# Triangular inverse of a gated delta rule in 64/34 diagonal blocks on quarters of TensorE

**Profiler page.** How to read it: one execution, slowest core, us unless ns; L and a number is a source line. 1 busy time by engine, 2 the same in 40 slices (tenths; PEclk the granted TensorE clock), 3 DMA queues, 4 the chain that set the end, 5 groups by cost and what they waited for, 6 DMA issues and landing times.

```text
span 7244.3 us, 182898 instructions
## 1 busy us (share of the span) xinstructions
PE 6865.3 (95%) x58114; PEld 6015.0 (83%) x58114; DVE 5442.9 (75%) x16029; ACT 3506.4 (48%) x10370; POOL 2910.1 (40%) x8196
## 2 busy tenths in 40 slices
PE   4999999999999999999999999999999999999998
PEld 3888888888888888888888888888888888888887
DVE  3877777777777777777777777777777777777775
ACT  2544544545445445455454454454554544444543
POOL 1444443434444344444344443444343444444442
PEclk7999999999999999999999999999999999999998
DMA  2222222222222222222222222222222222222221
GB/s 63 50 51 57 52 50 55 50 55 49 55 51 52 51 57 52 50 58 48 55 52 52 50 52 50 58 52 50 56 49 56 52 52 51 52 50 58 52 47 37
DMA packets 1278518, 378.42 MB, mean 52 GB/s; under 512 B 1236794, under 2 KB 1250004, under 8 KB 1277238
## 3 DMA queue, kind: packets, MB, share of 16 engines
q1 hardware_dynamic: 1277622, 366.40, 24.5%
HBM read 225.96 MB, written 140.31 MB: 51 GB/s over the span
## 4 chain that ended last, share of the span: by engine, by line
PE 86%; DMA 8%; issue 3%; DVE 1%; ACT 1%; SPq 1%; POOL 0%; ACTq 0%; DVEq 0%; POOLq 0%
PE bank L525 38%; PE bank L454 10%; PE bank L620 6%; PE bank L421 5%; PE bank L465 5%; DMA xt<-inverses 4%; DMA inverses<-inv 4%; PE bank L507 4%; PE bank L477 3%; PE bank L554 2%; PE bank L517 2%; PE bank L612 2%; PE bank L495 1%; PE bank L596 1%; PE bank L586 1%
## 5 line engine op out<-in xcount | busy, mean ns | idle before, releaser
L1338 DVE TENSOR_TENSOR y<-bank,mask 98x392 f32<-98x392 f32 x1024 | 575.7, 562 | 844.2 <-PE bank L525 842.7
L1082 POOL TENSOR_TENSOR oss<-oss,eps_head 98x8 f32<-98x8 f32 x256 | 51.3, 200 | 2673.0 <-DVE oss L1384 2673.0
L1261 DVE SCALAR_TENSOR_TENSOR yc<-bank,conv_w,yc 128x193 f32<-128x193 f32 (+2 forms) x3072 | 1054.0, 412 | 69.3 <-ACT yc L820 51.2
L525 PE MATMUL bank<-xn,mp 128*98 128x98 f32 x8192 | 932.4, 257 | 65.4 <-DMA xt<-inverses 64.2
L525 PEld LDWEIGHTS bank<-u,mp 56*98 56x98 f32 (+1 forms) x8192 | 788.2, 165 | 182.8 <-issue 124.4
L525 PE MATMUL bank<-u,mp 56*98 56x64 f32 (+1 forms) x8192 | 908.3, 253 | 4.4 <-ACT u L889 2.0
L1071 POOL TENSOR_TENSOR inv_tmp<-lanes,inv 56x12 f32<-56x12 f32 (+5 forms) x3072 | 792.4, 258 | 240.7
L525 PEld LDWEIGHTS bank<-xn,mp 128*98 128x98 f32 x8192 | 802.4, 168 | 101.2 <-DMA xt<-inverses 80.9
L454 PE MATMUL bank<-hT,w_qkv 128*128 128x196 f32 x4096 | 882.7, 364 | 0.0
L1076 POOL TENSOR_TENSOR inv<-inv,inv_tmp 56x12 f32<-56x12 f32 (+5 forms) x3072 | 775.6, 252 | 241.3 <-POOL inv_tmp L1071 0.2
L454 PEld LDWEIGHTS bank<-hT,w_qkv 128*128 128x128 f32 x4096 | 748.7, 210 | 0.0
(11 more groups left out here) (160 smaller groups left out, 13919.9 us busy)
## 6 DMA issues: line engine op xcount, KB each, us to landing
blocks<-mp SPq DMA_DIRECT2D x512, 150.1 KB
xn<-inverses SPq DMA_DIRECT2D x256, 300.1 KB
xt<-inverses SPq DMA_DIRECT2D x256, 300.1 KB
xT<-in_x SPq DMA_DIRECT2D x64, 588.0 KB, 4.2
inverses<-inv SPq DMA_DIRECT2D x512, 42.9 KB
h_kept<-h_new SPq DMA_DIRECT2D x64, 196.0 KB
h<-h_kept SPq DMA_DIRECT2D x64, 196.0 KB
out<-out_t SPq DMA_DIRECT2D x64, 196.0 KB
```

Source lines behind the costliest of these rows:

```text
L525: mm = pe.matmul(into[0:C, h_ * w:(h_ + 1) * w], lhsT(h_), rhs(h_), start=True, stop=True)
L1261: V.scalar_tensor_tensor(yc[:, tile, late:], bank[4 + half][:, r * T:(r + 1) * T - late], w, yc[:, tile, late:], ALU.mult, ALU.add).then_i ...
L1338: V.tensor_tensor(y[:, c], quad(bank[2 + c], C), over(mask[:, LEVEL + lv, :], QH, 1), ALU.mult).then_inc(sem["y_ready"], 1)
```

**Old kernel.**

| | before |
|---|---|
| median of 3 runs | 7185.1 us |
| profiled execution, its own time | 7246.18 us |
| its span | 7244.3 us |
| mean granted clock of TensorE | 0.97 |
| TensorE matmuls (PE) busy | 6865.3 us (95%) |
| TensorE weight loads (PEld) busy | 6015.0 us (83%) |
| VectorE (DVE) busy | 5442.9 us (75%) |
| ScalarE (ACT) busy | 3506.4 us (48%) |
| GpSimd (POOL) busy | 2910.1 us (40%) |

**Reference program.**

```python
def step(S, xs):                       # for each token
    q_t, k_t, v_t, g_t, b_t = xs
    S = S * jnp.exp(g_t)[..., None, None]
    kv = jnp.einsum('bhk,bhkv->bhv', k_t, S)
    S = S + jnp.einsum('bhk,bhv->bhkv', k_t, (v_t - kv) * b_t[..., None])
    o_t = jnp.einsum('bhk,bhkv->bhv', q_t, S)
    return (S, o_t)
...
h = tok(x)
h = h + attn(layernorm(h))
h = h + ffn(layernorm(h))
```

**Patch.**

- Blocks are 16 x 16 (the last one partly beyond row 98), and the chunk is split at 64, not 56. Joining in two levels gives the inverse of rows 0 to 63 and, apart from it, of rows 64 to 97.
- The inverse is kept compact: rows 0 to 63 hold the upper block in columns 0 to 63, rows 64 to 97 the lower block in columns 0 to 33. `both` multiplies the two blocks of a head by two products, each on its own diagonal quarter of the array, where `four` had one product of 98 x 98. The transposes of `turn_x` become products with the identity. `solve_2` and `solve_3` give rows 64 to 97 alone.
- ScalarE issues the DMAs that bring the inverted blocks back, in the slot before the one that uses them; SyncE issued them a slot earlier. Instead of two DMAs into the tiles of all 98 rows there are four.
- GpSimd's inversion has 30 steps for 26, in four parts for two. VectorE reads and updates 64 columns a head for 98.
- The order within the slot changes on TensorE, ScalarE, VectorE and GpSimd. The loops over the images get `hint_back_edge=True`, and TensorE and SyncE get a semaphore increment ahead of some waits.

```diff
--- before.py
+++ after.py
@@ -28,16 +28,17 @@
 F = 128
 NE = 8
 EPS_LN, EPS_HEAD = 1e-5, 1e-6
-BK = 14
-NB = C // BK
+BK = 16
+NB = -(-C // BK)
 NA = NC * QH
-ROW = C
+ROW = NB * BK
 BLOCK = BK * ROW + BK
 PLANE = NB * BLOCK
 LEVELS = [BK, 2 * BK]
...
-SPLIT = BK - 1
+PARTS = [1, 5, 8, 11, BK - 1]
 TOP = 4 * BK
+LOW = C - TOP
...
+
+
+def on_diagonal(ap, plane, at, n):
+
+    return bass.AP(tensor=ap.tensor, offset=plane * NA * PLANE + at * (ROW + 1), ap=[[ROW, n], [PLANE, NA], [1, n]])
 
 
 def by_row(ap, plane, c, n):
...
@@ -270,7 +275,7 @@
             for p in range(NP):
                 slot(0, p, False, NI > 1)
             if NI > 2:
-                with eng.Fori(1, NI - 1) as b:
+                with nc.Fori(1, NI - 1, engines=(eng.engine,), hint_back_edge=True) as b:
                     for p in range(NP):
                         slot(b, p, True, True)
             if NI > 1:
...
                 sp.wait_ge(sem["blocks_out"], value(b, "blocks_out", 32 * (p + 1)))
+                if not is_first(b, p):
+                    sp.sem_inc(sem["sp_opened"], 1)
+                    sp.wait_ge(sem["inv_step"], before(b, p, "inv_step", 2 * BK - 2))
                 sp.dma_start(lanes[:], by_lane(t["blocks"], 0)).then_inc(sem["lanes_loaded"], 16)
-
-            def from_lanes(b, p):
-
-                sp.wait_ge(sem["inv_t_ready"], value(b, "inv_t_ready", p + 1))
-                for r in range(2):
-                    sp.dma_start(by_lane(t["inverses"], r), inv[:, r]).then_inc(sem["inv_out"], 16)
-                if not (isinstance(b, int) and b == 0 and p < 2):
-                    sp.wait_ge(sem["y_psum"], value(b, "y_psum", 4 * (p - 1)) if p > 1 else
-                               value(b - 1, "y_psum", 4 * (NP + p - 1)))
-                sp.wait_ge(sem["inv_out"], value(b, "inv_out", 32 * (p + 1)))
-                for r, dst in enumerate((xn[:, p % 2], xt[:, p])):
-                    sp.dma_start(dst.rearrange("p c h n -> p (c h) n"), by_row(t["inverses"], r, 0, NC)
-                                 ).then_inc(sem[f"inv_back_{p % 2}"], 16)
 
             def keep_h(b):
                 sp.wait_ge(sem["h_ready"], value(b, "h_ready"))
...
@@ -520,39 +510,46 @@
                 mm.then_inc(sem["pairs_psum"], 1)
 
 
-            def four(into, lhsT, rhs, w):
+            top, low = slice(0, TOP), slice(TOP, C)
+
+            def both(into, lhsT, rhs, w):
+
                 for h_ in range(QH):
-                    mm = pe.matmul(into[0:C, h_ * w:(h_ + 1) * w], lhsT(h_), rhs(h_), start=True, stop=True)
+                    pe.matmul(into[top, h_ * DH:(h_ + 1) * DH], lhsT(h_, top, TOP), rhs(h_, top, TOP),
+                              start=True, stop=True)
+                    mm = pe.matmul(into[low, h_ * DH:h_ * DH + w], lhsT(h_, low, LOW), rhs(h_, low, w),
+                                   start=True, stop=True)
                 return mm
 
             def level_y(b, p, lv, c):
 
                 par = p % 2
                 if lv == 0:
-                    pe.wait_ge(sem[f"inv_back_{p % 2}"], value(b, f"inv_back_{p % 2}", 32 * (p // 2 + 1)))
+                    pe.wait_ge(sem[f"inv_back_{p % 2}"], value(b, f"inv_back_{p % 2}", 64 * (p // 2 + 1)))
                     if not is_first(b, p):
                         pe.wait_ge(sem["xt_ready"], before(b, p, "xt_ready", 2))
                 else:
                     pe.wait_ge(sem["x_turned"], value(b, "x_turned", nth(p, c)))
-                four(bank[2 + c], lambda h_: mp[:, p, c, h_, 1, :], lambda h_: xn[:, par, c, h_, :], C
+                pe.sem_inc(sem["pe_opened"], 1)
+                both(bank[2 + c], lambda h_, s, n: mp[s, p, c, h_, 1, s], lambda h_, s, n: xn[s, par, c, h_, 0:n], LOW
                      ).then_inc(sem["y_psum"], 1)
 
             def level_x(b, p, lv, c):
 
-                par = p % 2
                 pe.wait_ge(sem["y_ready"], value(b, "y_ready", 4 * p + 2 * lv + c + 1))
+                pe.sem_inc(sem["pe_opened"], 1)
                 if lv == 0:
-                    four(bank[2 + c], lambda h_: xt[:, p, c, h_, :], lambda h_: y[:, c, h_, :], C
+                    both(bank[2 + c], lambda h_, s, n: xt[s, p, c, h_, 0:n], lambda h_, s, n: y[s, c, h_, 0:n], LOW
                          ).then_inc(sem["xn_psum"], 1)
                 else:
-                    four(bank[2 + c], lambda h_: y[:, c, h_, :], lambda h_: xt[:, p, c, h_, :], C
+                    both(bank[2 + c], lambda h_, s, n: y[s, c, h_, 0:n], lambda h_, s, n: xt[s, p, c, h_, 0:n], LOW
                          ).then_inc(sem["xt_psum"], 1)
 
             def turn_x(b, p, c):
                 pe.wait_ge(sem["xn_ready"], value(b, "xn_ready", nth(p, c)))
-                for h_ in range(QH):
-                    mm = pe.transpose(bank[2 + c][0:C, h_ * C:(h_ + 1) * C], xn[0:C, p % 2, c, h_, :], eye)
-                mm.then_inc(sem["x_turn_psum"], 1)
+                pe.sem_inc(sem["pe_opened"], 1)
+                both(bank[2 + c], lambda h_, s, n: xn[s, p % 2, c, h_, 0:n], lambda h_, s, n: ident[s, s], LOW
+                     ).then_inc(sem["x_turn_psum"], 1)
 
             def solve_1(b, p, c):
 
@@ -563,7 +560,8 @@
                     pe.wait_ge(sem["xt_ready"], value(b, "xt_ready", 2 * p + 2))
                     if not is_first(b, p):
                         pe.wait_ge(sem["u_ready"], before(b, p, "u_ready", 2))
-                four(bank[1], lambda h_: xt[:, p, c, h_, :], lambda h_: rv[:, p, c, h_, :], DH
+                pe.sem_inc(sem["pe_opened"], 1)
+                both(bank[1], lambda h_, s, n: xt[s, p, c, h_, 0:n], lambda h_, s, n: rv[s, p, c, h_, :], DH
                      ).then_inc(sem["u1_psum"], 1)
 
             def solve_2(b, p, c):
...
@@ -571,13 +569,19 @@
                 pe.wait_ge(sem["u1_ready"], value(b, "u1_ready", nth(p, c)))
                 if c == 0 and not is_first(b, p):
                     pe.wait_ge(sem["o1_ready"], before(b, p, "o1_ready", 1))
-                four(bank[0], lambda h_: mp[0:TOP, p, c, h_, 1, :], lambda h_: u1[0:TOP, c, h_, :], DH
-                     ).then_inc(sem["w_psum"], 1)
+                pe.sem_inc(sem["pe_opened"], 1)
+                for h_ in range(QH):
+                    mm = pe.matmul(bank[0][low, h_ * DH:(h_ + 1) * DH], mp[top, p, c, h_, 1, low], u[top, c, h_, :],
+                                   start=True, stop=True)
+                mm.then_inc(sem["w_psum"], 1)
 
             def solve_3(b, p, c):
                 pe.wait_ge(sem["w_ready"], value(b, "w_ready", nth(p, c)))
-                four(bank[1], lambda h_: xt[:, p, c, h_, :], lambda h_: w_[:, c, h_, :], DH
-                     ).then_inc(sem["u2_psum"], 1)
+                pe.sem_inc(sem["pe_opened"], 1)
+                for h_ in range(QH):
+                    mm = pe.matmul(bank[1][low, h_ * DH:(h_ + 1) * DH], xt[low, p, c, h_, 0:LOW], w_[low, c, h_, :],
+                                   start=True, stop=True)
+                mm.then_inc(sem["u2_psum"], 1)
 
             def state(b, p):
 
@@ -600,8 +604,10 @@
 
             def output(b, p, c):
                 pe.wait_ge(sem["u_ready"], value(b, "u_ready", nth(p, c)))
-                four(bank[1 - c], lambda h_: mp[:, p, c, h_, 0, :], lambda h_: u[:, c, h_, :], DH
-                     ).then_inc(sem["o_psum"], 1)
+                for h_ in range(QH):
+                    mm = pe.matmul(bank[1 - c][0:C, h_ * DH:(h_ + 1) * DH], mp_all[:, p, c, h_, 0, :],
+                                   u_all[:, c, h_, :], start=True, stop=True)
+                mm.then_inc(sem["o_psum"], 1)
 
...
@@ -676,9 +682,9 @@
                 a, n, t_ = (ahead(b, p, more, 3), ahead(b, p, more, 1), behind(b, p, tail))
                 i = ahead(b, p, more, 2)
                 is_tail, is_head = (p == 1 and tail, p == 0 and more)
+                if a:
+                    project(*a, 0)
                 solve_1(b, p, 0)
-                if a:
-                    project(*a, 0)
                 if is_tail:
                     if more:
                         pe.wait_ge(sem['gate_sum'], value(b + 1, 'gate_sum'))
@@ -691,17 +697,17 @@
                 solve_2(b, p, 0)
                 if i:
                     turn_v(*i)
-                if n:
-                    level_y(*n, 0, 0)
+                if a:
+                    project(*a, 1)
                 solve_3(b, p, 0)
                 if a:
-                    project(*a, 1)
-                if n:
-                    level_x(*n, 0, 0)
+                    project_z(*a, 0)
+                    project_z(*a, 1)
                 output(b, p, 0)
-                if n:
-                    level_y(*n, 0, 1)
                 state(b, p)
+                if a:
+                    sums(*a)
+                carry(b, p)
                 if t_:
                     if is_head:
                         pe.wait_ge(sem['h_ready'], value(b + 1, 'h_ready'))
@@ -718,48 +724,44 @@
```

(189 more changed lines are left out.)

70 lines of the change are left out of this document (27 added, 43 removed).

**Outcome.** Run time went up by 6.2%.

The changed kernel takes 7638.0 us (median of 4 runs, 7615.0 to 7647.2), and the kernel before 7187.7 us beside it: the ratio is 1.0622, with a 95% interval of 1.0596 to 1.0649. The change makes the kernel 6.2% slower, about 450 us.

A forecast was written before the change was run, and what follows sets the result against it. TensorE, busy 95% of the span, was taken to bound the kernel. 7185 - 560 (quarter products) - 130 (loop hint) + 230 (new waits) = 6725 us, given as 6720, range 6350 to 7080 us.

The forecast's parts named there:

- A group of quarter products: TensorE, six of eight groups per chunk: sixteen instructions on two diagonal quarters take 0.5 us, against about 0.69 us before.
- 560 us of saving: TensorE over 256 slots: 2.9 us saved per slot by quarter products, less 0.7 us for more changes of array shape.
- The hint at the loops: Jump at the loop's end, once per image: removes most of TensorE's 174.5 us of issue waits, say 130 us.
- New waits: TensorE waiting for inverses that return only one slot ahead: 0.9 us per slot, 230 us in all.
- VectorE was to be waited for more often: VectorE reads narrower tiles but becomes the engine TensorE waits for more often; no separate size given.
- The sum: Whole kernel: 7185 - 560 - 130 + 230 = 6725 us.
- The rival: TensorE: quarter groups cost 0.7 us without overlap, inverses about 3 us late every slot; near 7500 us; slower overall 0.10.

**Why the prediction was wrong.**

The forecast was 6720 us, from 6350 to 7080, with 0.87 for faster. Measured were 7638 us, slower by 6.2%.

**What decided.** TensorE's clock. Its mean fell from 0.97 to 0.832. The clock has two levels, 1.2 and 2.4 GHz, so a mean m means a share of 2 x (1 - m) at the lower one: 435 us of the profiled 7244 us before, 2564 us of 7631 us after. Where TensorE sets the pace, half of the added 2129 us is lost, up to 1065 us. The kernel grew by 450 us, so up to some 600 us of saving were there and were more than eaten. One filler product (its result is overwritten) of 512 columns ahead of the carry products, once a slot, brought the clock back to 0.967 and the kernel to 0.966 of the time of before (from 1.062 with the change as it was), with the filler's own time in it. The time at the lower level fell from 2564 to 460 us, worth up to 1052 us; the filler took 261 us, and the span came down by 659 us. That shows that the clock was the cause.

**What makes it fall.** Neither half of the change does it alone. With the new order, loop hint and ScalarE's issues but whole-array products, the clock was 0.992 and the kernel took 0.994 of the time of before; but in that kernel TensorE hardly waits for the state (the recurrence's matrix, copied by ScalarE, which the carry products read), 3.1 us for 109.3 us. With the quarter products in the old order, where they stand among wide products, the clock was 0.964 and the ratio 1.001. Together they put one thin stretch behind another: the sums of 2 and 8 columns, a wait for the state of 0.44 us in the mean, the small carry products, and then the products of all levels one after another on quarters. 232 of the 254 falls begin within 2.5 us of the start of the carry products, and 134 of the 254 last over 13 us, through most of the quarters; 118 last under 4 us, and 11 of the 256 slots have none within 3 us of that start. With a wide product ahead of every quarter group 173 of 184 falls lasted under 4 us. A wide filler in the middle of the stretch, where nothing waits, brought the clock from 0.832 to 0.897 and left the kernel at 1.056, as 358 us of its own time and 68 us more in which TensorE was not busy took most of the gain. A filler ahead of the carry products that covers the wait with products of 2 columns left the kernel at 1.037 and the clock at 0.87. With ScalarE's DMA issues back on SyncE and nothing in place of the wait, only 6 of 113 falls began there; the clock fell elsewhere, about half of the times behind a new wait of over 1 us, and the ratio was 1.044 with the clock at 0.876. So what starts the fall is time with next to no columns ahead of the quarters, idle or filled with thin products; that is argued from these runs together, and no single one separates it. Roughly, covering the wait was worth 2.4% of the time and the columns another 6.8%; the two fillers don't take the same time, so the split is no closer than that.

The Trainium skill, in "TensorE: Matmul & The Clock Gate", section "A second HAM failure mode: psum-queue depth-cycling", tells of a kernel in which TensorE idles for moments between groups of matmuls, and so often that its clock swings between the two levels. The traces agree: the two new waits of the slots last 1.7 us at most. The run with the thin filler goes beyond it, as there the wait for the state was gone and the clock was still 0.87.

**The steps of the forecast, one by one.**

- *A group of quarter products was put at 0.5 us, since halves of the rows had been seen to overlap, which made 560 us of saving.* Right at the full clock: 0.54 us, with its share of the change of shape in it, against 0.69 us for a whole-array group. With the wide filler ahead of the carry and the clock at 0.967 TensorE was busy 6514 us, 261 us of them for the filler; the other 6253 us are 612 us fewer than before. At half the clock a quarter group is 0.95 us, and the gain becomes a loss. The Trainium skill, in "TensorEngine Tiling (Array Packing)", section "Key Properties", says that separate tiles can run weight loads and matmuls in parallel; the trace agrees, with 59 ns from pair to pair of a 64-wide and a 34-wide product.
- *The hint at the loops was to take most of 174.5 us of waits called issue, in which TensorE waits for nothing that the profile shows.* They are 6.1 us after, ahead of the first products of the loop. With the order alone 47.9 us are left, and with the wide filler ahead of the carry, the fastest kernel with the hint, 129.4 us. So how much shows depends on the rest of the slot, and 130 us of gain for the hint are not shown; it was not run alone.
- *New waits were put at 230 us, as inverses that return late, and VectorE was to be waited for more often.* The size is right by luck, 249 us: the inverses cost 1.2 us, the largest new wait for VectorE is 12.3 us in all, and TensorE waits for ScalarE's copies of `u` (part of the solution) and `st` (the state). For `st` ScalarE's own DMA issues stand ahead on the chain, one of them with 1.24 us.
- *The sum took every term at the clock of before.* This is the step that failed, and the 560 us saved on quarter products is the term that it overturned: 2564 us of the execution ran at the lower level, for 435 us before. No term of the sum and no rival spoke of the clock.
- *The rival was that quarters don't overlap and inverses come 3 us late in every slot, for 7500 us.* It came near the time by luck: neither of the two happened, and its own terms add up to 7185 + 768 - 130 = 7823 us, not 7500.

The trace of before had the warning. The eight product instructions of one projection take 1.38 us elsewhere and 2.20 us a little behind a wait of 0.7 us for the inverses, and the granted clock there (the third figure from the end of the last line) is 0.50; the change takes columns out of the array while it keeps TensorE's time on narrow work.

```profile
3640.40 1.38 PE bank L454 x8
...
3668.94 2.20 PE bank L454 x8
```

```profile
3668.00:3670.00 2.00, 2.00 (x10) 2.00 (x10) 1.32 (x4) 0.39 (x1) 0.10 (x1) 0.50 0.08 5
```

What stays open: why the fall is long in some slots and short or missing in others with the same products; which of the thin pieces around the carry (the sums of 2 and 8 columns, the wait for `u`, the carry products) weighs most, as only the wait for the state was covered or moved; and what the change would bring in an order that needs no filler.

**What to carry to other kernels.**

Before giving TensorE narrower or smaller products to save its time, look at what stands around them. A saving in columns that leaves a long unbroken stretch of small products behind a thin or idle one can halve the clock in that stretch, as it did here in about half of the slots, and a busy share of 94% hides it; the granted clock shows it at once. Keep wide products between the small groups, above all behind waits, and try one wide dummy product there: it is a cheap test, and here it was worth 9% of the time.

**What the runs showed of the hardware that was not expected.**

- More work made the kernel faster: 256 products of 128x98 by 512 columns took the ratio from 1.062 to 0.966.
- The clock fell behind waits of at most 1.7 us, in one slot with TensorE busy 1.50 of 2.00 us, and did not come back for 14 us although TensorE was busy in all of them.
- The wait need not be there: covered with products of 2 columns, it left 167 of 209 falls at the same place, and the mean clock at 0.87; one product of 512 columns instead left none there and 0.967.
- A product instruction of 64x64 on one quarter and one of 34x34 on the diagonal one go through in 59 ns together; one whole-array instruction of 98 columns before took 2.08 us / 24 = 87 ns.
